# An attention block in float32 halves: attention-times-value in two streams, one transposition moved to VectorE, and a new order at the period's ends

## The diff under test

- The low and high halves of v stand side by side in 128 stationary columns (`vdiag` is laid out anew and not cleared any more), and attention streams the two halves of the probabilities through them: two matmuls in place of three. The product of high v lands in rows 0 to 63 of the bank and that of low v in rows 64 to 127. ScalarE copies the second into `soft`, VectorE adds the first, and ScalarE and VectorE then split the sum of 128 partitions into high and low at once.
- y is no longer transposed by TensorE against the identity (4 matmuls a half), but by VectorE in blocks of 32 by 32. Its features then stand in another order, which the loads of two weights (`wd`, `worg`) and the expert weights follow. ScalarE adds the context to both halves of y; VectorE did the second.
- VectorE transposes v of the next group, and reduces the mix masks of group g+3, at the end of the pass; it did both in the pass that needs them. GpSimd's mask product moves with them.
- The first two query pieces of the next group stand one place earlier in TensorE's list: one before the output projection, one between the scores of pairs 1 and 2. Between the scores of pair 3 and the mix there is none left.
- ScalarE's and VectorE's lists are put in an order to match.

```diff
...
-        vdiag = sb("vdiag", [P, (2 * GB + 1) * 4 * HD], F32R)
+        vdiag = sb("vdiag", [P, GB, 2, 4 * HD], F32R)
...
-        def av_part(half, q):
-            return avbank[q][0:64].rearrange("p a (b h s) -> p h s (a b)", b=2, h=HC)[:, 4 * half:4 * half + 4]
+        def av_part(half, q, s):
+            return avbank[q][64 * s:64 * s + 64].rearrange("p a (b h s) -> p h s (a b)", b=2, h=HC)[:, 4 * half:4 * half + 4]
+        def o_sum(q):
+            return soft[:, q, :].rearrange("p (h n) -> p h n", h=PH)
+        def o_all(b, s, q):
+            return o_of(b)[:, s, :, q * P:(q + 1) * P]
...
-        def o_part(b, s, half, q):
-            return o_of(b)[64 * half:64 * half + 64, s, :, q * P:(q + 1) * P].rearrange("p h (s b) -> p h s b", b=4)
+        def o_sum_part(half, q):
+            return o_sum(q)[64 * half:64 * half + 64].rearrange("p h (s b) -> p h s b", b=4)
...
+            def load_by_block(name):
+                rows = w_d[name].rearrange("(c l) (r n) -> r l c n", l=SEQ, r=PH)
+                for r in range(PH):
+                    sp.dma_start(raw[name][SEQ * r:SEQ * (r + 1)], rows[r]).then_inc(w_in[name][0], 16)
...
-                    vs = [vdiag[:, (s * GB + n) * 4 * HD:(s * GB + n + 2) * 4 * HD] for s in (HI, LO)]
-                    ps = [probsT[:, s, n].rearrange("p a b -> p (a b)") for s in (HI, LO)]
-                    mm = split_mm(avbank[q][:, m // 2, m % 2 * GT:(m % 2 + 1) * GT],
-                                  vs[HI], vs[LO], ps[HI], ps[LO], True, True)
+                    v_both = vdiag[:, n].rearrange("p s n -> p (s n)")
+                    for s in (HI, LO):
+                        mm = pe.matmul(avbank[q][:, m // 2, m % 2 * GT:(m % 2 + 1) * GT], v_both,
+                                       probsT[:, s, n].rearrange("p a b -> p (a b)"), start=s == HI, stop=s == LO)
                 mm.then_inc(av_mm, 1)
             def out_proj(b, q):
-                pe.wait_ge(o_hi, 2 * (NQ * b + q + 1))
-                pe.wait_ge(o_lo, 2 * (NQ * b + q + 1))
+                pe.wait_ge(o_hi, NQ * b + q + 1)
+                pe.wait_ge(o_lo, NQ * b + q + 1)
...
-            def transpose_y(b, q):
-                pe.wait_ge(y_t[q], b + 1)
-                for m in range(4):
-                    mm = pe.transpose(ytbank[q][:, m * P:(m + 1) * P], tmp[:, q, m * P:(m + 1) * P], kp("ident"))
-                mm.then_inc(yt_mm, 1)
...
+                    queries(g + 1, 0)
                     pe.wait_ge(out_add, NQ * (b - 1) + 1)
                     out_proj(b, 0)
                     pe.wait_ge(out_add, NQ * b)
                     out_proj(b, 1)
                 scores(g, 0)
                 scores(g, 1)
-                queries(g + 1, 0)
+                if first:
+                    queries(g + 1, 0)
+                else:
+                    queries(g + 1, 1)
                 scores(g, 2)
                 scores(g, 3)
-                queries(g + 1, 1)
+                if first:
+                    queries(g + 1, 1)
                 if more:
                     mix(g + 2)
                 conv(b, 0)
                 queries(g + 1, 2)
                 pe.wait_ge(q_lo, 2 * (g + 1) + 1)
                 conv(b, 1)
-                transpose_y(b, 0)
                 queries(g + 1, 3)
-                transpose_y(b, 1)
...
-            lora_up(b, 1, (0,))
-            transpose_y(g, 0)
-            transpose_y(g, 1)
-            lora_up(b, 1, (1,))
+            lora_up(b, 1)
...
+            def o_copy_lo(b, q, half):
+                act.wait_ge(av_mm, NQ * b + q + 1)
+                copy(o_sum_part(half, q), av_part(half, q, LO)).then_inc(o_copy, 1)
             def o_split(b, q):
-                act.wait_ge(av_mm, NQ * b + q + 1)
-                for half in range(2):
-                    copy(o_part(b, HI, half, q), av_part(half, q)).then_inc(o_hi, 1)
+                act.wait_ge(o_add, 2 * (NQ * b + q + 1))
+                copy(o_all(b, HI, q), o_sum(q)).then_inc(o_hi, 1)
             def xph_split(b, q):
                 act.wait_ge(xph_in[q], 16 * (b + 1))
                 copy(xphase[:, HI, 4 * q:4 * q + 4, 1:P + 1],
                      xin[:, q * DIM:(q + 1) * DIM].rearrange("p (b j) -> p b j", b=4)).then_inc(xph_hi, 1)
-            def y_context(b):
-                act.wait_ge(y_mm, NQ * b + 1)
+            def y_context(b, q):
+                act.wait_ge(y_mm, NQ * b + q + 1)
+                if q == 1 and not is_last(b):
+                    act.wait_ge(v_ready, b + 2)
                 for m in range(4):
-                    last = act.activation(tmp[:, 0, m * P:(m + 1) * P], ybank[0][:, m * P:(m + 1) * P], ACT.Identity,
-                                          bias=ctxb[:, bass.ds(b * GB + m, 1)])
-                last.then_inc(y_t[0], 1)
+                    last = act.activation(tmp[:, q, m * P:(m + 1) * P], ybank[q][:, m * P:(m + 1) * P], ACT.Identity,
+                                          bias=ctxb[:, bass.ds(b * GB + 4 * q + m, 1)])
+                last.then_inc(y_t[q], 1)
             def y_split(b, q):
-                act.wait_ge(yt_mm, NQ * b + q + 1)
+                act.wait_ge(y_tr, NQ * b + q + 1)
...
+                o_copy_lo(b, 0, 0)
+                o_copy_lo(b, 0, 1)
+                o_copy_lo(b, 1, 0)
                 o_split(b, 0)
+                o_copy_lo(b, 1, 1)
+                if not first:
+                    act.wait_ge(v_tr, g + 1)
+                    act.wait_ge(k_spread, 16 * HC * (g + 1))
+                    kv_split(g + 1)
...
-                act.wait_ge(v_tr, g + 1)
-                act.wait_ge(k_spread, 16 * HC * (g + 1))
-                kv_split(g + 1)
-                if first:
+                if first:
+                    act.wait_ge(v_tr, g + 1)
+                    act.wait_ge(k_spread, 16 * HC * (g + 1))
+                    kv_split(g + 1)
                     split_weight("wd", 2)
                     split_weight("wd", 3)
                 elif more:
                     x_split(g + 2)
+                if not first:
+                    xph_split(b, 0)
                 exp(g, 0)
-                xph_split(b, 0)
-                exp(g, 1)
+                if first:
+                    xph_split(b, 0)
+                    exp(g, 1)
+                act.wait_ge(s_mm, PAIRS * (g + 1))
                 q_split(g + 1, 0)
+                if not first:
+                    exp(g, 1)
                 xph_split(b, 1)
                 exp(g, 2)
                 exp(g, 3)
-                y_context(b)
+                y_context(b, 0)
                 if more:
                     act.wait_ge(c1_mm, NQ * (g + 3))
                 probs_split(g, 0)
                 y_split(b, 0)
+                if more:
+                    c1_bias(g + 2, 0)
+                y_context(b, 1)
                 probs_split(g, 1)
                 y_split(b, 1)
                 if more:
-                    c1_bias(g + 2, 0)
...
-                pool.wait_ge(zeroed, 3)
+                pool.wait_ge(zeroed, 2)
                 pool.wait_ge(v_tr, g + 1)
                 if not (isinstance(g, int) and g == 0):
                     pool.wait_ge(av_mm, NQ * g)
-                pool.tensor_tensor(
-                    vdiag[:, 0:2 * GB * 4 * HD].rearrange("p (n c d) -> p n c d", c=4, d=HD),
-                    vnat.rearrange("p (n e) -> p n e", e=2 * HD)[:, :, HD:2 * HD].unsqueeze(2)
-                    .to_broadcast((P, 2 * GB, 4, HD)),
-                    kp("quad").unsqueeze(1).unsqueeze(3).to_broadcast((P, 2 * GB, 4, HD)),
-                    ALU.mult).then_inc(v_ready, 1)
+                for s in (HI, LO):
+                    last = pool.tensor_tensor(
+                        vdiag[:, :, s, :].rearrange("p b (c d) -> p b c d", c=4),
+                        vnat.rearrange("p (s b e) -> p s b e", s=2, b=GB)[:, s, :, HD:2 * HD].unsqueeze(2)
+                        .to_broadcast((P, GB, 4, HD)),
+                        kp("quad").unsqueeze(1).unsqueeze(3).to_broadcast((P, GB, 4, HD)), ALU.mult)
+                last.then_inc(v_ready, 1)
...
-            def front_and_back(g, first=False, more=True):
-                if more:
+            def front_and_back(g, first=False, more=True, ahead=True):
+                if first:
...
+                if ahead:
+                    mix_product(g + 3)
             front_and_back(1, first=True)
-            with pool.Fori(2, GROUPS - 2) as g:
+            with pool.Fori(2, GROUPS - 3) as g:
                 front_and_back(g)
-            front_and_back(GROUPS - 2, more=False)
+            front_and_back(GROUPS - 3, ahead=False)
+            front_and_back(GROUPS - 2, more=False, ahead=False)
...
+            def o_total(b, q, half):
+                dve.wait_ge(o_copy, 2 * (NQ * b + q) + half + 1)
+                dve.tensor_tensor(o_sum_part(half, q), av_part(half, q, HI), o_sum_part(half, q), add)\
+                   .then_inc(o_add, 1)
             def o_rest(b, q):
```

(120 more changed lines are left out.)

## The program it belongs to

```python
# x: (64, 32, 512), cond: (64, 128)
att = softmax(mlp(cond)); c1 = einsum('boi,bih->boh', att @ weight, x) + bias    # channel mix per batch
q = c1 @ Wq                       # 32 heads of 16
k, v = split(c1 @ Wkv)            # one key and one value head for all
p = softmax(where(causal, q k^T / 4 + alibi, -inf))
x = x + (p v) @ Wo
y = conv1d(x, 9 taps, 4 groups, over the 512 features) + cond @ cW^T + bias
coef = softmax(mean_s(y) @ Wq2^T @ keys^T / sqrt(128))                           # 8 experts
x = x + y @ W_org^T + sum_e coef_e (y @ down_e) @ up_e
```

## Baseline

| what | value |
|---|---|
| three runs | 388.44, 388.53, 391.16 us, median 388.53 |
| the profiled execution | 389.7 us, span 387.9 us, granted clock 0.991 |
| TensorE matmul busy | 363.5 us (94%) in 2200 matmuls |
| TensorE weight load, VectorE, ScalarE, GpSimd busy | 321.0, 280.8, 149.6, 160.5 us |
| share of the ending chain by engine | TensorE 70%, VectorE 2%, DMA 2%, ScalarE 1% |
| starts of the multiplication of v by its mask in three periods (line 995) | 145.96, 188.87, 231.74 us |
| TensorE in 120 to 325 us | no idle time put down to a wait |

### Profiler output for the unedited kernel

The page is one execution under the profiler, slowest core; times in us unless marked ns, Lnnn a source line. Parts: engine busy times, 40 slices in busy tenths (PEclk is TensorE's granted clock), DMA queues, the critical chain, the costliest instruction groups (busy, mean ns, idle before and its releaser), DMA issues.

```text
span 387.9 us, 6193 instructions
## 1 busy us (share of the span) xinstructions
PE 363.5 (94%) x2200; PEld 321.0 (83%) x2200; DVE 280.8 (72%) x495; ACT 149.6 (39%) x277; POOL 160.5 (41%) x140
## 2 busy tenths in 40 slices
PE   3999789897999999999999999999999996899996
PEld 2689678786898998989898998889898985797795
DVE  2858998876687948985788848994589747785343
ACT  4645754461325422642336321551244413431200
POOL 4486755875346305660447215730246025410000
PEclk9999999998999999999999999999999998999999
DMA  8838104010322112410340022110341003202101
GB/s 277 308 95 294 29 20 144 2 27 3 108 84 82 29 53 82 135 27 0 108 143 28 18 84 92 41 27 0 125 148 21 8 29 108 81 2 81 54 29 54
DMA packets 22642, 29.87 MB, mean 77 GB/s; under 512 B 2400, under 2 KB 12768, under 8 KB 22624
## 3 DMA queue, kind: packets, MB, share of 16 engines
q1 hardware_dynamic: 21872, 28.18, 22.5%
q10 hardware_dynamic: 752, 1.45, 1.1%
HBM read 19.13 MB, written 8.39 MB: 71 GB/s over the span
## 4 chain that ended last, share of the span: by engine, by line
PE 70%; DVE 2%; DMA 2%; ACT 1%; issue 1%; POOL 0%; SPq 0%
PE rows L401 9%; PE feat L401 8%; PE rows L403 8%; PE rows L402 8%; PE feat L402 8%; PE feat L403 8%; PE score L401 4%; PE score L403 4%; PE score L402 4%; PE aux L401 2%; PE aux L402 2%; PE aux L403 2%; PE aux L541 1%; DMA swap<-x 1%; PE score L456 1%
## 5 line engine op out<-in xcount | busy, mean ns | idle before, releaser
L1008 POOL TENSOR_TENSOR soft<-soft,smx 128x512 f32<-128x512 f32 x32 | 33.7, 1052 | 49.7 <-DVE smx L1230 49.5
L995 POOL TENSOR_TENSOR vdiag<-tmp,keep 128x1024 fp32r<-128x1024 f32 x8 | 15.8, 1971 | 88.6 <-PE aux L403 88.5
L767 ACT ACTIVATE soft<-soft 128x512 f32<-128x512 f32 x32 | 20.1, 630 | 66.5 <-POOL soft L1008 66.3
L1019 POOL TENSOR_TENSOR soft<-soft,srec 128x512 f32<-128x512 f32 x32 | 35.7, 1119 | 14.5 <-DVE srec L1237 14.2
L401 PE MATMUL feat<-y,wd 128*128 128x256 f32 x128 | 36.7, 287 | 0.0
L401 PE MATMUL feat<-c,wq 128*128 128x256 f32 x128 | 36.6, 286 | 0.0
L402 PE MATMUL feat<-y,wd 128*128 128x256 f32 x128 | 36.2, 283 | 0.0
L403 PE MATMUL feat<-y,wd 128*128 128x256 f32 x128 | 36.2, 283 | 0.0
L403 PE MATMUL feat<-c,wq 128*128 128x256 f32 x128 | 36.2, 283 | 0.0
L402 PE MATMUL feat<-c,wq 128*128 128x256 f32 x128 | 36.1, 282 | 0.0
L724 ACT ACTIVATE probsT<-soft 128x512 fp32r<-128x512 f32 x32 | 19.9, 631 | 23.7 <-DVE soft L1248 23.6
(11 more groups left out here) (236 smaller groups left out, 1133.2 us busy)
## 6 DMA issues: line engine op xcount, KB each, us to landing
xin<-swap SPq DMA_DIRECT2D x16, 256.0 KB, 2.5
x<-in_x SPq DMA_DIRECT2D x14, 256.0 KB, 2.6
swap<-x SPq DMA_DIRECT2D x14, 256.0 KB, 2.4
out<-x SPq DMA_DIRECT2D x14, 256.0 KB, 2.0
staging<-in_x SPq DMA_DIRECT2D x6, 512.0 KB, 4.4
kdiag<-kv_hl SPq DMA_DIRECT2D x60, 32.0 KB, 2.0
wq_raw<-in_wq SPq DMA_DIRECT2D x2, 512.0 KB, 8.5
wo_raw<-in_wo SPq DMA_DIRECT2D x2, 512.0 KB, 10.7
```

Source lines behind the costliest of these rows:

```text
L767: act.activation(soft[:, p, :], soft[:, p, :], ACT.Exp).then_inc(s_exp, 1)
L995: pool.tensor_tensor(vdiag[:, 0:2 * GB * 4 * HD].rearrange("p (n c d) -> p n c d", c=4, d=HD), vnat.rearrange("p (n e) -> p n e", e=2 * HD ...
L1008: pool.tensor_tensor(s, s, smx[:, p, :].unsqueeze(2).to_broadcast((P, 2 * HC, SEQ)), ALU.subtract).then_inc(s_sub, 1)
L1019: pool.tensor_tensor(s, s, srec[:, p, :].unsqueeze(2).to_broadcast((P, 2 * HC, SEQ)), ALU.mult).then_inc(s_norm, 1)
```

## Measured

New time over old: 1.0145, so slower.

| | before | after |
|---|---|---|
| runs | 388.44, 388.53, 390.76, 391.16 us | 394.45, 394.89, 396.32, 396.95 us |
| median | 389.64 us | 395.61 us |
| ratio, 95% interval | 1 | 1.0145 (1.0112 to 1.0178) |
| profiled execution / its span | 389.7 / 387.9 us | 396.3 / 394.5 us |

What follows compares the result with a forecast made beforehand. TensorE, busy for all 40 us from 200 to 240 us, was taken to set the time. Five middle periods bring about 7.5 us, the ends 1.5 to 2: 388.5 - 9 = 379.5 us, between 375.5 and 384.5.

Steps and rivals of the forecast that it cites:

- What leaves TensorE: Attention matmuls (0.96 us) and y's eight transposes (0.9 us) leave TensorE's stream each period; 14.7 us over eight groups.
- VectorE then has some 2 us more per period, about 33 of 41: it still fits: VectorE per period: added transposes and sums, less one context addition and two halved subtractions, were said to fit.
- The moved query piece: Put before the output projection, it hides that; no longer between last scores and channel mix, it costs 0.3 us per period.
- 0.3 us of stall before the mix: Per period, the channel mix waits for VectorE's bias additions, with no query piece after the last scores: 0.3 us.
- The ends: Outside the five middle periods, 1.5 to 2 us gained of the other 5.5 or so.
- The longer way of the last group's attention output: Last group: copy, sum, split and remainder before the exchange through memory, some 1.5 to 2 us longer.
- The counter-case: y's bias, transpose, split and remainder serial behind probability work: 2.5 us waited in eight periods, about 394 us; slower 0.03.
- The whole side of the slower outcomes: Forecast chance that the whole kernel becomes slower by over 1%: 0.03.

## Looking back

### Why the prediction was wrong

It forecast 379.5 us, between 375.5 and 384.5; the kernel took 395.6, against 389.6 before.

- **What leaves TensorE: right.** Attention takes 0.95 us per half instead of 1.43, and the eight transposes are gone: 1.84 us in each middle period (from one group's attention to the next), which took 42.9 us before. If nothing else had moved, it would take 41.05 us; it took 43.3. Of these 2.2 us too much, 1.7 are two new waits of TensorE that belong to y, 0.4 go with the new order and the two streams (they stay when y goes back), and 0.1 is spread.
- **"VectorE then has some 2 us more per period, about 33 of 41: it still fits": the step that failed.** The load was forecast well enough (34.0 us of a period of 43.3, after 33.0 of 42.9: it rose by 1 us and not by 2), but a share of a period says nothing about when its results come. VectorE works through one list in order, and y's transposition was put into its fullest stretch, between the softmax totals and the hidden values. Its first transposition began 1.0 us after ScalarE had the data ready, behind another transposition and a total; the second remainder of y ended 2.85 us after the start of the base product instead of 1.67, and the hidden values came late by what VectorE's slack of 0.47 us did not take up. TensorE waits 0.94 us before the base product and 0.74 before the up-projection in each middle period, together almost twice the 0.88 us that the transposes had cost it. The chain itself is part of it and not only the list: between its second transposition and its second remainder VectorE stands idle for 0.74 us, until ScalarE has split the half. Other work of the list put into that gap was not tried.
- **The main cause of the loss is y's new way over VectorE, in that list.** With y transposed by TensorE again and everything else of the change kept, the kernel took 387.8 us (ratio 0.9983, 0.995 to 1.0017, to the kernel before) with periods of 42.4 us and no wait of TensorE in them. So y's way costs the changed kernel 1.6%, 6.3 us. Put alone into the kernel before, the same way neither gained nor lost (389.7 us against 389.4), with a wait before the up-projection in the place of the transposes: it costs only together with the rest of the change, above all with the moved query pieces, without which there is no wait before the base product.
- **How y's way costs time, in the middle and outside it.** In the new order, VectorE's work on y beside its remainders orders the periods: 0.69 us (context of one half) 42.4, 1.4 us (two transpositions) 43.3, 2.1 us (both) 43.6 at the least, the last with 400.3 us for the kernel. Moving 1.28 us of other work out of that stretch took the wait before the up-projection away and brought the period to 42.6 us. In that run the whole did not gain (397.9 us): the last three stages took 3.8 us more than in the changed kernel, in part because the moved work came too late for an attention that has no up-projection ahead of it, in part behind a late remainder whose cause stays open. With the first transposition 0.8 us earlier as well it took 394.6 us, with periods of 42.3 to 42.7. So the middle is only about half of what y's way costs: of the 9.0 us between the profiled executions with y on VectorE and on TensorE, 4.7 lie outside the four stages from group 1 to group 5, where a late y costs TensorE up to 1 us more at a time (3.3 us of waiting before the first up-projection instead of 2.3) and the granted clock is more often at its lower level.
- **One more wait was moved ahead of the softmax.** VectorE's remainder of the convolution's second half, which needs the exchange through memory, now comes before the softmax totals. Where the data come late, y is late with everything else: between the attention of group 1 and that of group 2 that remainder took 1.25 us behind 0.42 of waiting, TensorE waited 1.84 us before the base product, and the stage took 44.3 us instead of 43.2. In the kernel before VectorE had 1.30 us of waiting at that remainder and TensorE none before base. With y on TensorE again and this order kept, the data came in time, and the stage took 42.4 us; so whether the order alone would cost anything is not shown.
- **ScalarE's additions were a wrong suspect.** The second half's context stands there as four pieces (1.15 us) behind other work; given back to VectorE, where it takes 0.65 us ahead of the first half's remainder, y came later, not earlier, and the kernel took 400.3 us.
- **The moved query piece: half right.** It was said to hide the attention output, and it does: with the pieces put back, TensorE waits 1.45 us before the output projection and the kernel took 397.2 us. Its absence was also said to cost 0.3 us of stall before the mix. There it cost 0.4 us (scores 1.69 instead of 1.46, mix 1.52 instead of 1.38); but it also took 1.4 us of cover from between the scores and the convolution, which y's chain needed. With the pieces put back the wait before the base product was gone. In the stage without a mix TensorE waits 1.5 us before the convolution. That second effect was not in the sum.
- **The ends: one term right, the sum wrong.** The longer way of the last group's attention output was put at 1.5 to 2 us; two streams alone cost 1.7 us in the last stage (42.7 instead of 41.0), as the output goes through copy, sum, split and remainder before the exchange through memory. But the ends together were to gain 1.5 to 2 us, and in the profiled executions they lost 4.5: the last stage alone took 44.0 us, 3.0 more. With y back on TensorE the ends came out even (the last stage 1.6 us longer, the one ahead of it 1.9 shorter). Two streams, alone in the kernel before, were no gain at all: 396.7 us. With query pieces and early work to cover them they bring 0.5 of 0.96 us per middle period, about 2.2 us from group 1 to group 5, and nothing at the ends: hence 387.8 us and not 380, even without y's part.
- **The counter-case named the mechanism.** The prediction's own way to the other side had bias, transposition, split and remainder of y one after another behind probability work, 2.5 us of waiting in each of eight periods, 394 us. The waits were of that kind but of 1.7 us in a middle period, and the ends did the rest, so that its time comes near the measured one in part by luck. The whole side of the slower outcomes had been given 3%. The Trainium skill (Perfetto Trace Analysis, Identifying Performance Opportunities) takes Vector's occupancy as a fair measure of its closeness to its limit, and has one look for what ends the gaps of the most contended engine. The trace agrees only in part: VectorE's 74% after the change told nothing of the loss, and TensorE had no gap in the middle before the change, so that the view of its waits could not show how near the next ones were. The 0.47 us that the coefficient product waited for TensorE did show it: that was VectorE's whole slack there.
- **Transposes were cheaper on TensorE than they look.** In the list of groups one has 273 ns, but four take 0.35 us of the stream, against 0.69 to 0.73 us for VectorE's one instruction. The Trainium skill (VectorE: DVE Perf Modes, The three transpose paths) gives 390 ns on TensorE and 311 ns on VectorE for 128 by 128 bf16 values, VectorE's being blocks of 32 by 32 only. No run here measures that case alone; for float32 in a full stream this trace gives the opposite order.

### What to carry to other kernels

Work taken from the engine that is never idle pays only if the chain that replaces it still ends before its reader would start: for each value handed over, compare the end of the last producer with the start of its reader, not busy shares. The slack of an in-order list is the idle time of its instructions that wait for the bottleneck engine; here it was 0.47 us, and of 1.2 us of lateness 0.7 came through as a wait. Look at the first and last passes by themselves: about half of what y's way cost was there. When a change bundles moves, take one out at a time: here the part that looked freest carried the loss, and the part that cost most when alone (two streams) was harmless with its cover.

### What the chip showed unexpectedly

In a stretch where TensorE mostly waits, its granted clock fell after the change and not before it. Two stretches of 2 us and what followed, in the kernel after the change (stretch, its length, then busy us of PE, PEld, DVE, ACT, POOL, granted clock, DMA share, GB/s):

```profile
44.00:46.00 2.00, 0.90 (x8) 0.90 (x8) 1.89 (x4) 1.28 (x3) 2.00 (x2) 1.00 0.16 33
46.00:48.00 2.00, 0.32 (x3) 0.11 (x1) 2.00 (x3) 1.98 (x4) 1.81 (x2) 1.00 0.00 0
48.00:50.00 2.00, 1.50 (x7) 1.53 (x8) 1.93 (x6) 0.71 (x2) 0.48 (x1) 0.55 0.00 0
50.00:52.00 2.00, 1.34 (x5) 0.98 (x5) 2.00 (x3) 0.59 (x1) 2.00 (x2) 0.50 0.00 0
```

and in the kernel before:

```profile
44.00:46.00 2.00, 1.65 (x12) 1.49 (x12) 1.90 (x4) 1.67 (x4) 2.00 (x2) 1.00 0.00 0
46.00:48.00 2.00, 0.29 (x3) 0.30 (x3) 2.00 (x3) 1.80 (x4) 1.03 (x1) 1.00 0.00 0
```

The first group's attention waits for its probabilities in both, but with 8 matmuls a half instead of 12 TensorE is busy for 1.22 of these 4 us instead of 1.94, and the clock stood at 0.50 (1.2 GHz) from about 48 to 55 us. It did so at this place in every profiled kernel with two streams and in neither of the two without. The channel mix that follows took 3.14 us instead of 1.75. In the slowest kernel of the experiments (400.3 us) the clock also fell twice behind a wait of 2.1 to 2.2 us before the base product, and the matmuls of 512 columns started 0.43 us apart there instead of 0.23: the first half of that product took 4.41 us instead of 2.83. So a wait can cost more than its own length.

How much of the 6 us is due to this was not separated; the traces give a bound. The mean clock over the span was 0.974 after the change and 0.991 before, which with only the two levels 1 and 0.5 makes 20.5 and 6.8 us at the lower one. An estimate from these: the 13.7 us more cost at most half of their length, 6.8 us, if TensorE was busy throughout. With y back on TensorE the mean was 0.991 again. The clock can thus be one of the ways by which y's late results cost time at the ends. It is not the cause in the middle: from 200 to 240 us it was 1.00 before and after.
